# Small loads first and waits at their users, one spare weight piece issued ahead of a scatter's landing, two projection products behind PV

### What does this kernel compute?

```python
x = x + attn(layernorm(x), Wq, bq, Wk, bk, Wv, bv, Wo, bo, rel_bias)
#   Q, K, V = projections;  scores = Q K^T / 8 + rel_bias[clip(i - j, -128, 128) + 128]
#   softmax(scores) V, then Wo
x = x + ffn(layernorm(x), gate_w, w1, b1, w2, b2)
#   probs = softmax(x gate_w^T);  top 2 of 8 experts
#   expert e: relu(x w1[e] + b1[e]) w2[e] + b2[e], widths 1024 -> 4096 -> 1024
#   y = sum of the two experts' rows times their probabilities
```

### What does the change do?

In the first stage the loads of the query and key biases (4 KB each) move from behind the x tiles to the front of the sync queue. VectorE's three waits ahead of the layer norm loop (biases, constants in V's tile, V's bias) go to the first V eviction and the first chunk eviction. The gate weight gets its own semaphore; TensorE waits for the identity alone at its start, and for the gate weight ahead of the output projection. In the expert stage, from block 1 on, the first spare W1 piece of block b + 2 is issued ahead of the wait for the scatter of block b - 1 and ahead of the gather of rows. In attention the last two products of a projection chunk go behind the PV products of the same step.

```diff
     def sync_prog(e):
         e.dma_start(b2f[:], b2_d).then_inc(S.b2_in, 16)
+        e.dma_start(bq_sb[:], bq_d).then_inc(S.consts, 16)
+        e.dma_start(bk_sb[:], bk_d).then_inc(S.consts, 16)
         for ts in range(4):
...
         for ts in range(4, NTS):
             e.dma_start(XI[ts][:], x_d[ts * 128:(ts + 1) * 128]).then_inc(x_in[ts // 2], 16)
-        e.dma_start(bq_sb[:], bq_d).then_inc(S.consts, 16)
-        e.dma_start(bk_sb[:], bk_d).then_inc(S.consts, 16)
...
         e.dma_start(gw_sb[:].rearrange("p (c e) -> p c e", c=NDC),
-                    gwT_d.rearrange("(c p) e -> p c e", p=128)).then_inc(S.castc, 16)
+                    gwT_d.rearrange("(c p) e -> p c e", p=128)).then_inc(S.gw_in, 16)
...
                 load_w2(b, 3)
+                if after:
+                    e.wait_ge(sw_mv[0], b + 1)
+                    load_w1_ahead(b + 2, 0)
                 e.wait_ge(S.y_out, 16 * b)
...
             gather_rows(b)
             if after:
-                for i in range(NSW):
+                for i in range(1 if b else 0, NSW):
                     e.wait_ge(sw_mv[i], b + 1)
                     load_w1_ahead(b + 2, i)
...
     def pe_prog(e):
-        e.wait_ge(S.castc, 32)
+        e.wait_ge(S.castc, 16)
...
             if n is not None and s % 4 == 1:
                 project(n, 3, 6)
+            if g >= LAG:
+                weighted_values(g - LAG)
             if n is not None and s % 4 == 2:
                 project(n, 6, NDC)
-            if g >= LAG:
-                weighted_values(g - LAG)
             if n is not None and s % 4 == 0:
                 project(n, 0, 3)
...
         e.wait_ge(S.wot_in, 16)
+        e.wait_ge(S.gw_in, 16)
         e.wait_ge(S.pv_ev, 8 * NPAIR)
...
         def chunk_evict(n):
             c, m, tb = CHUNKS[n][:3]
             bank = chunk_bank(n)
+            if n == 0:
+                e.wait_ge(S.consts, 32)
...
         def v_evict(v):
+            if v == 0:
+                e.wait_ge(S.pool_ones, 4)
+                e.wait_ge(S.bv_in, 16)
             e.wait_ge(S.v_mm, v + 1)
...
-        e.wait_ge(S.consts, 32)
-        e.wait_ge(S.pool_ones, 4)
-        e.wait_ge(S.bv_in, 16)
         for ts in range(NTS + 4):
```

More of the change, by code:

```diff
@@ L88 @@
     "xr2_in0", "xr2_in1", "xr2_in2",
-    "consts", "castc", "eps", "pool_ones",
+    "consts", "castc", "gw_in", "eps", "pool_ones",
     "ln_stats", "ln_aggr", "ln_sqrt", "ln_recip", "ln_rstd", "ln_apply", "ln_trans", "ln_copy",
```

### What did one profiled run look like?

The page is one execution under the profiler, slowest core; times in us unless marked ns, Lnnn a source line. Parts: engine busy times, 40 slices in busy tenths (PEclk is TensorE's granted clock), DMA queues, the critical chain, the costliest instruction groups (busy, mean ns, idle before and its releaser), DMA issues.

```text
span 2269.7 us, 45348 instructions; the slowest of 8 cores (2174.5 to 2269.7 us)
## 1 busy us (share of the span) xinstructions
PE 1866.7 (82%) x16422; PEld 1117.9 (49%) x16559; DVE 950.9 (42%) x1489; ACT 983.1 (43%) x1877; POOL 666.6 (29%) x605
## 2 busy tenths in 40 slices
PE   0978888888887773798798897878977987978998
PEld 0433222232222332576476576565765755756765
DVE  1766676667766655432233233132332322323331
ACT  0549988889989432222132133121322312322322
POOL 1000121212113620543233342323422422324441
PEclk9999999999999995799999998989988998989999
DMA  8255688777768399517817748377385286682100
GB/s 221 76 57 73 93 112 108 112 121 112 115 118 172 109 217 202 116 44 136 212 32 150 214 90 207 105 151 228 75 172 153 58 149 188 128 217 64 30 5 1
DMA packets 100749, 280.51 MB, mean 124 GB/s; under 512 B 49295, under 2 KB 49423, under 8 KB 93240
## 3 DMA queue, kind: packets, MB, share of 16 engines
q0 software_dynamic: 80928, 234.58, 52.5%
q1 hardware_dynamic: 19608, 43.02, 6.6%
HBM read 1241.06 MB, written 77.25 MB: 581 GB/s over the span
## 4 chain that ended last, share of the span: by engine, by line
PE 45%; DMA 28%; issue 13%; DVE 7%; ACT 5%; SPq 2%; POOL 1%; DVEq 0%; ACTq 0%; POOLq 0%
PE p_ps L845 15%; PE p_ps L867 14%; DMA W<-w,widx 12%; DMA W<-w2b,widb 8%; PE PV L751 5%; ACT PH L1338 4%; PE VA L694 3%; PE PJ L663 2%; PE SR L730 2%; DVE PH L1041 2%; DMA rd<-RCP 2%; DMA DEN<-U 2%; DVE U L1062 1%; DMA xn<-LN 1%; DMA bk_sb<-bk_c 1%
## 5 line engine op out<-in xcount | busy, mean ns | idle before, releaser
L1375 ACT ACTIVATE HID<-p_ps,b1x 128x128 bf16<-128x128 f32 x1248 | 354.4, 369 | 1022.8 <-PE p_ps L845 875.2
L845 PE MATMUL p_ps<-XT,W 128*128 128x128 bf16 x9984 | 608.9, 225 | 100.1 <-DMA W<-w,widx 71.7
L845 PEld LDWEIGHTS p_ps<-XT,W 128*128 128x128 bf16 x9984 | 593.2, 101 | 117.3 <-issue 108.1
L867 PE MATMUL p_ps<-W,HID 128*128 128x512 bf16 x2418 | 548.4, 384 | 56.1 <-DMA W<-w,widx 35.2
L1338 ACT ACTIVATE PH<-SR,BIAS 128x1024 bf16<-128x1024 f32 x512 | 531.5, 1116 | 77.0 <-PE SR L730 45.9
L867 PEld LDWEIGHTS p_ps<-W,HID 128*128 128x128 bf16 x2496 | 242.5, 99 | 362.0 <-issue 87.2
L1245 DVE COPY W<-SW 128x8192 bf16<-128x8192 bf16 x114 | 264.3, 2321 | 254.8 <-PE p_ps L845 172.9
L1288 DVE SCALAR_TENSOR_TENSOR XR<-p_ps,TAB,XR 128x512 f32<-128x512 f32 x78 | 55.0, 746 | 702.6 <-PE p_ps L867 486.4
L751 PE MATMUL PV<-PH,VT 128*65 128x512 bf16 x1024 | 270.3, 388 | 61.6 <-DVE U L1062 60.0
L481 POOL TENSOR_TENSOR CTX<-U,RB 64x512 bf16<-64x512 f32 x64 | 88.7, 1386 | 459.0 <-DMA RB<-rd 457.1
L751 PEld LDWEIGHTS PV<-PH,VT 128*65 128x65 bf16 x1024 | 103.3, 112 | 208.8 <-issue 133.3
(11 more groups left out here) (181 smaller groups left out, 1115.7 us busy)
## 6 DMA issues: line engine op xcount, KB each, us to landing
w2b<-w POOLq DMA_DIRECT2D x42, 1024.0 KB, 15.7
W<-w POOLq DMA_DIRECT2D x8, 2048.0 KB, 24.9
XI<-x SPq DMA_DIRECT2D x16, 512.0 KB, 26.4
RB<-rd SPq DMA_DIRECT2D x64, 128.0 KB, 7.1
out<-X SPq DMA_DIRECT2D x16, 512.0 KB, 20.8
ET<-rexp SPq DMA_DIRECT2D x16, 448.0 KB, 7.0
X<-x POOLq DMA_DIRECT2D x11, 512.0 KB, 21.9
xn<-LN SPq DMA_DIRECT2D x16, 256.0 KB, 19.8
```

Of the source, the lines that this page charges most:

```text
L845: m = e.matmul(p1_slot(n), W1[:, o:o + 128], XT[:, xo + dc * BLK:xo + (dc + 1) * BLK], start=(dc == 0), stop=(dc == NDC - 1))
L867: m = e.matmul(p2_ps[half][:], HID[:, fc * BLK:(fc + 1) * BLK], W2[:, o:o + 512], start=False, stop=(fc == 31))
L1375: e.activation(HID[:, fc * BLK:(fc + 1) * BLK], p1_slot(n), AF.Relu, bias=b1x[:, (b % 2) * 32 + fc:(b % 2) * 32 + fc + 1], scale=1.0).then ...
```

### How fast was the old version?

| what | value |
|---|---|
| median of 3 runs | 2269.88 us (2264.59 to 2285.4) |
| the profiled execution's own time | 2271.24 us |
| its span, slowest core | 2269.7 us |
| spans of the other cores | 2174.5 to 2259.4 us |
| busy TensorE / ScalarE / VectorE / GpSimd | 1866.7 / 983.1 / 950.9 / 666.6 us |
| 0 to 60 us: TensorE busy, DMA | 1.83 us, 209 GB/s |
| 60 to 120 us: TensorE busy | 59.68 us |
| 300 to 500 us: TensorE, ScalarE busy | 169.95, 172.37 us |
| 1400 to 1700 us: TensorE busy, DMA | 258.50 us, 157 GB/s |
| granted TensorE clock, that core | 0.942 |

### What happened to the run time?

The change makes the kernel faster: 2206.39 us median of 5 runs (2203.4 to 2350.04) against 2285.4 us (2264.59 to 2294.8) of the kernel before in the same comparison. The profiled execution took 2232.86 us, its span is 2231.3 us on core 5, so it is one of the longer ones of the new kernel.

The account below looks back on a forecast made before the run. It took the layer norm start as in series with all that follows, attention as fuller on ScalarE, and the expert stage as waiting for weight pieces: 2270 - 19 - 5 - 20 = 2226 us, 8 times in 10 between 2198 and 2252.

Parts of the forecast that it names:

- The start, 19 us forecast: Layer norm start: small bias loads first, V weight then lands last, first V product at 39 to 41 us; about 19 us.
- Attention, 5 us forecast: Attention: two products behind a half's last PV hide about 0.4 us of each copy into U; counted 5 us.
- ScalarE is the fuller engine there, so I count 5 us: Attention: TensorE waits 60.0 us for copies, ScalarE only 45.9 us for scores, so the gain is counted as 5 us.
- The expert stage, 20 us forecast: Expert stage: first spare piece no longer behind the scatter wait; 3 us at each of seven changes, counted as 20 us.
- Where an expert changes, the queue of pieces starts about 8 us earlier: Expert stage, at each change of expert: pieces start about 8 us earlier, 3 us of it counted at each of seven.
- The way to a slower kernel: Expert changes: row gather behind a 2 MB piece, XR late, slip 6 us or more each, near 2293 us; slower by over 1%: 0.04.

### Why was the prediction right in direction and range, and where its steps missed?

The prediction was 2226 us, a gain of 44 us; the kernel took 2206.39 us, a ratio of 0.9718 (0.9653 to 0.9783), some 64 us. Direction and range (2198 to 2252 us) held, and the gain was half as large again as forecast. The three terms were 19 us for an earlier start, 5 us in attention and 20 us in the expert stage. In what follows a mean core is the mean span of the four cores of a die, and the slower die is the one whose cores take some 55 us longer in the kernel before.

**The main cause of the gain.** The gain has three parts, of which the largest and surest is the start: with the small loads first and the waits at their users, the first V product on TensorE moves from 59.6 to 34.0 us (means of eight cores), all later stages move with it, and that part alone made a mean core 25.2 us faster on the faster die and 31.2 us on the slower one. The piece moved ahead of the scatter wait adds 19 to 23 us on the slower die, which sets the metric; the two products behind PV add 10 to 13 us on both.

**The start, 19 us forecast, 25.6 us measured.** The step was right in kind: the layer norm was held by two 4 KB loads queued behind all of x, and the V weight takes over as the last to land. The size was off because the V weight's issue was taken at about 5 us and is at 2.34 us, in the kernel before too, and because the load took 31.9 us in place of 33.8; it landed at 34.3 us. The step also left out a second wait beside the first. TensorE waited at its start for the gate weight, 16 KB that no product needs for another 700 us and that landed 46 to 48 us after its issue behind 2.5 MB in the same queue. With that wait alone put back into the changed kernel the first V product was at 55.3 us. So moving the bias loads without that wait would have brought about 4 us (an estimate: 59.6 less 55.3).

**Attention, 5 us forecast, 13.2 us measured.** The step was "ScalarE is the fuller engine there, so I count 5 us". Its mechanism held: two products now run while VectorE copies PV into U, and TensorE's waits for the copy fell from 56 places to 19. The size was wrong, because scores stand behind those waits in TensorE's order, so part of each came through to ScalarE: its waits for scores fell from 41.0 to 22.6 us. ScalarE was busy 543 us of a stage of 613.5 us and TensorE 518 us (means of eight cores), so ScalarE was the fuller one by little and had 70 us of room, more than the 5 us allowed for. With three products behind PV in the step before instead, where no copy follows, the stage stayed at 613.4 us, so it is the cover for the copy that pays.

**The expert stage, 20 us forecast, 19 to 23 us measured, by another way.** The step that failed is "Where an expert changes, the queue of pieces starts about 8 us earlier". Its first piece started 1.7 us earlier on the slower die and 2.6 us on the other, since in the block that loads pieces GpSimd waited only 1 to 3 us for the scatter; the 348.5 us of scatter waits lie mostly in the two blocks after it, behind the pieces. And the second and third pieces gained at most 0.3 us on the faster die and went out 0.5 to 0.7 us later on the slower one, as the row gather now stands between the first and the second. TensorE's wait for W1 stayed at 8 to 9 us a change, 61.2 us a core against 60.5. What the move did bring is in a new expert's second block on the slower die, 35.6 us before and 32.3 us with the piece moved alone: shorter gaps of TensorE for which the profile names no cause (3.6 us a block before, 1.9 us with the piece moved), and less time at the lower clock after them (5.2 and 2.0 us). In the profiled execution of the full change that block took 33.8 us; with the piece put back behind the scatter wait it was at 35.1 us, and the gain fell from 2.8% to 1.8%. Why one load issued earlier and one fewer behind the scatter thins these gaps stays open. A right number stood here on a wrong reason; that it came out near 20 us is luck.

**The way to a slower kernel.** It was the row gather queued behind a 2 MB piece. The gather does go out later in the block that loads pieces (7.6 us into it before, 10.2 to 11.2 us after), but it is needed only at that block's end, and that block stayed at 29.2 to 29.9 us.

### What carries over to other kernels?

Look for waits at the head of a stage that serve a later user, and count all of them: here two stood side by side, and putting one of them back cost 21.3 of the 25.6 us. A load issued on a busy queue completes behind what is ahead of it even when it moves no byte (here 33 us after its issue, behind three 2 MB pieces), so a wait for a skipped load is a wait for its neighbours. A total of waits by line says nothing of when they fall: before moving work ahead of a wait, look at that wait in the very block where the work is real.

### What did the runs show of the hardware that was not expected?

- A load of 4 KB took 1.7 to 4.2 us at the front of the sync queue and 18.6 to 23.5 us behind the x tiles (two loads on eight cores). An indirect load that moved nothing completed 33 us after its issue, with three 2 MB pieces ahead of it.
- One die of the chip is slower than the other in the same kernel: 2252.9 against 2198.2 us for a mean core on one chip (cores 4 to 7), 2251.0 against 2194.0 us on another (cores 0 to 3). Nearly all of it is in the expert stage (1325.2 against 1265.9 us), as gaps of TensorE with no releaser in the profile (25 to 33 us a core against none) and more time at the lower clock (135 to 159 us against 92 to 107 us).
- In the kernel before these gaps begin 1.8 to 2.5 us into the second block of a new expert and end 4 to 10 us into it, in the many small products of the first matrix; 25.2 of their 26.7 us a core lie there. In the profiled execution of the full change it was 19.6 of 30.7 us. The Trainium skill, Runtime: NRT & Kernel Launch, section Instruction fetch mechanics, says that the sequencer fetches its instructions ahead through a DMA queue of its own and that this is hidden; no run here shows whether the fetch is behind these gaps. In the kernel before, a packet of a queue that the profile calls instruction was in flight in 22 of the 165 gaps of over 0.15 us on the slower die.
